# An LSTM cell from pairs and a plain sum, with unread matmuls beside the recurrence

## The edit

The gates are put in the order i, f, g, o, three of them in one bank and o in another, with 8 steps a bank instead of 16. The first tanh now takes i, f and g into one tile whose fourth part is the cell; one VectorE operation makes both terms, (tanh i + 1) g and (tanh f + 1) c, and a plain sum replaces the scan. Besides, products that nobody reads go into spare columns of a bank not yet filled: in the encoder two before each last group of four and two or five behind it, in the decoder two and 10 or 13 in steps 2 to 18 of each 32.

```diff
+STEPS = 8
+SLOT_GATE = (I_, F_, G_, O_)
+QUIET = (2, 19)
+def pe_idle(nc, m, spare, count):
+    for _ in range(count):
+        nc.tensor.matmul(spare, m.ident16[:], m.xs[:, COLS:COLS + P], start=False, stop=True, skip_group_check=True)
+def pe_gates(nc, pe, m, c, n, h_hi, h_lo, ifg, o, spare, between):
+    z = (ifg[:, 0, :], ifg[:, 1, :], ifg[:, 2, :], o)
     pe.wait_ge(c.s_hi, n + 1)
     for w in (m.u_lo[c.d], m.u_hi[c.d]):
-        for g in range(4):
-            nc.tensor.matmul(z[g], w[:, g, :], h_hi, start=False, stop=False, skip_group_check=True)
+        for k, g in enumerate(SLOT_GATE):
+            nc.tensor.matmul(z[k], w[:, g, :], h_hi, start=False, stop=False, skip_group_check=True)
+    pe_idle(nc, m, spare, between)
     pe.wait_ge(c.s_lo, n + 1)
...
+        if g == G_:
+            last.then_inc(c.s_z_ifg, 1)
+    last.then_inc(c.s_z_o, 1)
+def act_gates(nc, act, c, n, ifg, o):
+    act.wait_ge(c.s_z_ifg, n + 1)
+    nc.scalar.activation(c.ifg_cell[:, 0:3, :], ifg, ACT.Tanh, scale=1.0 / Z_SCALE).then_inc(c.s_t_ifg, 1)
+    act.wait_ge(c.s_z_o, n + 1)
+    nc.scalar.activation(c.tanh_o[:], o, ACT.Tanh, scale=1.0 / Z_SCALE).then_inc(c.s_t_o, 1)
...
-    nc.vector.scalar_tensor_tensor(c.planes[:, 0:2, :, 1], c.tanh_fi[:], 1.0, c.cell_one[:], ALU.add, ALU.mult
+    nc.vector.scalar_tensor_tensor(c.terms[:], c.ifg_cell[:, 0:2, :], 1.0, c.ifg_cell[:, 2:4, :], ALU.add, ALU.mult
...
-    nc.vector.tensor_tensor_scan(pairs(c.scanned[:]), pairs(c.planes[:, 1]), pairs(c.planes[:, 0]), 0.0,
-                                 ALU.mult, ALU.add).then_inc(c.s_scan, 1)
+    nc.vector.tensor_tensor(c.twice_cell[:], c.terms[:, 0, :], c.terms[:, 1, :], ALU.add).then_inc(c.s_twice, 1)
...
 # encoder, TensorE
+                        spare = m.bank[4 * d + 2 * (1 - q % 2)][:, HALF - P:]
+                        pe_gates(nc, pe, m, ch[d], step, h[d][0][:], h[d][1][:], *at(d, step), spare, 2)
+                        if s % 2 == d and q + 1 < CHUNKS:
+                            fill(d, q + 1, s // 2)
+                            pe_idle(nc, m, spare, 2)
+                        else:
+                            pe_idle(nc, m, spare, 5)
 # decoder, TensorE
                         for j, start in tiles:
                             pe_part(j, start + step)
+                        if QUIET[0] <= step < QUIET[1]:
+                            pe_idle(nc, m, m.bank[2 * (1 - q % 2)][:, HALF - P:], 10 if s % 2 else 13)
```

More of the change, by code:

```diff
@@ L34 @@
 HALFCH = COLS // 2
+STEPS = 8
+CHUNKS = T // STEPS
+SLOT_GATE = (I_, F_, G_, O_)
 BIAS_MIX = 12 * H + D + E
@@ L44, in tools, with gate_banks @@
             lambda name: ctx.enter_context(nc.semaphore(name)))
+def gate_banks(m, k):
+    ifg = m.bank[k][:, 0:STEPS * 3 * B].rearrange("p (t g b) -> p t g b", t=STEPS, g=3)
+    return ifg, m.bank[k + 1][:, 0:STEPS * B].rearrange("p (t b) -> p t b", t=STEPS)
 class Links:
@@ L699, in __init__ @@
         self.d = d
[L700 to L707, removed]
+        self.ifg_cell = sb(f"ifg_cell_{name}", [P, 4, B], F32)
@@ L708, in __init__ @@
+        self.terms = sb(f"terms_{name}", [P, 2, B], F32)
+        self.twice_cell, self.tanh_o, self.out_gate, self.tanh_cell, self.h = (
+            sb(f"{part}_{name}", [P, B], F32) for part in ("twice_cell", "tanh_o", "out_gate", "tanh_cell", "h"))
+        (self.s_z_ifg, self.s_z_o, self.s_t_ifg, self.s_t_o, self.s_terms, self.s_out_gate, self.s_twice,
          self.s_cell, self.s_tanh_cell, self.s_hi, self.s_h, self.s_lo) = (sem(f"{s}_{name}") for s in (
-             "z_fi", "z_go", "t_fi", "t_go", "terms", "out_gate", "scan", "cell", "tanh_cell", "hi", "h", "lo"))
+             "z_ifg", "z_o", "t_ifg", "t_o", "terms", "out_gate", "twice", "cell", "tanh_cell", "hi", "h", "lo"))
@@ L711, in start @@
     def start(self, nc, own):
[L713 to L723, removed]
+        own.link(nc.vector.memset(self.twice_cell[:], 0.0))
+        nc.vector.memset(self.ifg_cell[:, 3, :], 0.0).then_inc(self.s_cell, 1)
@@ L728, in pe_gates @@
     pe.wait_ge(c.s_lo, n + 1)
[L729 to L740, removed]
+    for k, g in enumerate(SLOT_GATE):
+        last = nc.tensor.matmul(z[k], m.u_hi[c.d][:, g, :], h_lo, start=False, stop=True, skip_group_check=True)
+        if g == G_:
+            last.then_inc(c.s_z_ifg, 1)
@@ L743, in act_cell @@
+    last.then_inc(c.s_z_o, 1)
[4 more added lines that the diff above has]
+    nc.scalar.activation(c.tanh_o[:], o, ACT.Tanh, scale=1.0 / Z_SCALE).then_inc(c.s_t_o, 1)
 def act_cell(nc, act, c, n):
-    act.wait_ge(c.s_scan, n + 1)
-    nc.scalar.activation(c.tanh_cell[:], c.scanned[:, :, 1], ACT.Tanh, scale=0.5).then_inc(c.s_tanh_cell, 1)
+    act.wait_ge(c.s_twice, n + 1)
+    nc.scalar.activation(c.tanh_cell[:], c.twice_cell[:], ACT.Tanh, scale=0.5).then_inc(c.s_tanh_cell, 1)
@@ L748, in dve_terms, with dve_sum @@
 def dve_terms(nc, dve, c, n):
-    dve.wait_ge(c.s_t_fi, n + 1)
+    dve.wait_ge(c.s_t_ifg, n + 1)
     dve.wait_ge(c.s_cell, n + 1)
-    nc.vector.scalar_tensor_tensor(c.planes[:, 0:2, :, 1], c.tanh_fi[:], 1.0, c.cell_one[:], ALU.add, ALU.mult
+    nc.vector.scalar_tensor_tensor(c.terms[:], c.ifg_cell[:, 0:2, :], 1.0, c.ifg_cell[:, 2:4, :], ALU.add, ALU.mult
                                    ).then_inc(c.s_terms, 1)
-def dve_scan(nc, dve, c, n):
+def dve_sum(nc, dve, c, n):
     dve.wait_ge(c.s_terms, n + 1)
-    dve.wait_ge(c.s_t_go, n + 1)
-    pairs = lambda z: z.rearrange("p b two -> p (b two)")
-    nc.vector.tensor_tensor_scan(pairs(c.scanned[:]), pairs(c.planes[:, 1]), pairs(c.planes[:, 0]), 0.0,
-                                 ALU.mult, ALU.add).then_inc(c.s_scan, 1)
@@ L764, in dve_rest @@
-def dve_rest(nc, dve, c, scans):
-    nc.vector.tensor_scalar(c.out_gate[:], c.planes[:, 2, :, 0], 1.0, 0.5 * X_SCALE, ALU.add, ALU.mult
+    nc.vector.tensor_tensor(c.twice_cell[:], c.terms[:, 0, :], c.terms[:, 1, :], ALU.add).then_inc(c.s_twice, 1)
+def dve_rest(nc, dve, c, n, sums):
+    dve.wait_ge(c.s_t_o, n + 1)
+    nc.vector.tensor_scalar(c.out_gate[:], c.tanh_o[:], 1.0, 0.5 * X_SCALE, ALU.add, ALU.mult
                             ).then_inc(c.s_out_gate, 1)
-    dve.wait_ge(c.s_scan, scans)
-    nc.vector.tensor_scalar(c.cell_one[:, 0, :], c.scanned[:, :, 1], 0.5, None, ALU.mult).then_inc(c.s_cell, 1)
+    dve.wait_ge(c.s_twice, sums)
+    nc.vector.tensor_scalar(c.ifg_cell[:, 3, :], c.twice_cell[:], 0.5, None, ALU.mult).then_inc(c.s_cell, 1)
@@ L795, in encoder @@
         h = list(zip(m.enc_hi, m.enc_lo))
-        banks = [[[m.bank[4 * d + 2 * p + j][:].rearrange("p (g t b) -> p g t b", g=2, t=CH) for j in range(2)]
-                  for p in range(2)] for d in range(2)]
+        banks = [[gate_banks(m, 4 * d + 2 * p) for p in range(2)] for d in range(2)]
         def at(d, step):
-            p, s = divmod(step, CH)
-            s = CH - 1 - s if d else s
-            return [z[:, :, s, :] for z in banks[d][p]]
+            q, s = divmod(step, STEPS)
+            ifg, o = banks[d][q % 2]
+            s = STEPS - 1 - s if d else s
+            return ifg[:, s], o[:, s]
         with nc.Block() as block:
@@ L809, in _, with fill @@
             def _(pe):
[L810 to L817, removed]
+                def fill(d, q, k):
+                    g = SLOT_GATE[k]
+                    ifg, o = banks[d][q % 2]
+                    z = ifg[:, :, k, :] if k < 3 else o
+                    first = COLS + STEPS * B * (CHUNKS - 1 - q if d else q)
+                    nc.tensor.matmul(z, m.w_hi[d][:, g, :], m.xs[:, bass.ds(first, STEPS * B)],
+                                     start=(k in (0, 3)), stop=False, skip_group_check=True)
+                    nc.tensor.matmul(z, m.w_lo[d][:, g, :], m.xs[:, bass.ds(first, STEPS * B)],
                                      start=False, stop=False, skip_group_check=True)
@@ L822, in _ @@
                 for d in range(2):
[L823 to L836, removed]
+                    for k in range(4):
+                        fill(d, 0, k)
+                for step in range(T):
+                    q, s = divmod(step, STEPS)
+                    for d in range(2):
+                        spare = m.bank[4 * d + 2 * (1 - q % 2)][:, HALF - P:]
[5 more added lines that the diff above has]
+                            pe_idle(nc, m, spare, 5)
             @block.scalar
@@ L840, in _ @@
                 nc.scalar.activation(hello[:], m.ident[:, 0:1], ACT.Gelu)
[L841 to L847, removed]
+                for n in range(T):
+                    act_cell(nc, act, ch[1], n)
+                    act_gates(nc, act, ch[0], n, *at(0, n))
+                    act_cell(nc, act, ch[0], n)
+                    act_gates(nc, act, ch[1], n, *at(1, n))
                 act_cell(nc, act, ch[1], T)
@@ L857, in _ @@
                 nc.vector.memset(h[0][1][:], 0.0).then_inc(ch[0].s_lo, 1)
-                nc.vector.memset(ch[1].h[:], 0.0).then_inc(ch[1].s_scan, 1)
```

(44 more changed lines are left out.)

## The program it belongs to

```python
def step(carry, xw):                       # 1024 steps, one after the other; batch 16, hidden size 128
    h, c = carry
    z = xw + h @ U
    i, f, g, o = jnp.split(z, 4, axis=-1)
    i, f, g, o = sigmoid(i), sigmoid(f), tanh(g), sigmoid(o)
    c = f * c + i * g
    h = o * jnp.tanh(c)
    return (h, c), h
h_fwd = lstm(x @ Wf + bf, Uf)              # encoder: two directions over the tokens
h_bwd = lstm(x @ Wb + bb, Ub, reverse=True)
latent = concatenate([h_fwd, h_bwd])
dec = lstm(broadcast(latent) @ Wd + bd, Ud, return_sequences=True)   # decoder: the same input at each step
return dec @ Wo + bo                       # then residual, layernorm, experts
```

## The kernel as it stood

| what | value |
|---|---|
| measured, median of 3 (lowest, highest) | 4297.12 us (4296.41, 4299.64) |
| the profiled execution's own time, and its span | 4298.29 us, 4296.5 us |
| busy: PE, weight loads, VectorE, ScalarE | 3358.3, 2057.4, 3339.2, 1759.9 us |
| granted clock of TensorE, 1000 to 1800 us (encoder) | 0.50 |
| same, 3000 to 3500 us (decoder) | 0.70 |
| starts of the forward hidden state in the encoder | 1000.02, 1001.84 us |
| starts of the cell's tanh in the decoder, clock 0.50 | 3002.05, 3003.80, 3005.55, 3007.30, 3009.63, 3011.38, 3013.52, 3015.84, 3017.80 us |
| same, clock 1.00 | 3019.53, 3021.27, 3023.00, 3024.74, 3026.47 us |

### One profiled run, no edit

One profiled execution on the slowest core, in us unless ns is written; L12 is line 12 of the kernel. 1 busy time (PEld: TensorE's weight loads), 2 busy tenths in 40 slices (PEclk: granted clock), 3 DMA queues, 4 the chain that ended last, 5 costly groups with the idle time before them and its releaser, 6 DMA issues. The chain is left out here.

```text
span 4296.5 us, 136120 instructions
## 1 busy us (share of the span) xinstructions
PE 3358.3 (78%) x46409; PEld 2057.4 (48%) x46409; DVE 3339.2 (78%) x23280; ACT 1759.9 (41%) x9834; POOL 86.3 (2%) x131
## 2 busy tenths in 40 slices
PE   6888788888788888888887587777778777777777
PEld 2232366666566666666666344444444444444443
DVE  5767799999999999999999666676666766666675
ACT  3333344444444444444444333333333333333333
POOL 7000000000000000000000000000000000000000
PEclk8888755555555555555555577666776666777667
DMA  3000000000000000000000000000000000000000
GB/s 83 15 20 20 9 3 3 3 3 3 3 3 3 3 3 3 3 3 3 3 3 3 4 5 5 6 6 7 6 5 5 6 7 6 7 5 7 5 7 6
DMA packets 49505, 32.47 MB, mean 8 GB/s; under 512 B 37661, under 2 KB 46877, under 8 KB 48806
## 3 DMA queue, kind: packets, MB, share of 16 engines
q1 hardware_dynamic: 48806, 23.77, 2.1%
HBM read 15.37 MB, written 8.39 MB: 6 GB/s over the span
## 5 line engine op out<-in xcount | busy, mean ns | idle before, releaser
L727 PE MATMUL bank<-enc_hi,u_lo 128*128 128x16 f16 x8192 | 563.4, 179 | 366.8 <-DVE enc_hi L775 363.5
L727 PEld LDWEIGHTS bank<-enc_hi,u_lo 128*128 128x128 f16 x8192 | 377.4, 107 | 729.0 <-DVE enc_hi L775 729.0
L727 PE MATMUL bank<-ring_hi,u_lo 128*128 128x16 f16 x4096 | 275.1, 177 | 443.3 <-DVE ring_hi L775 431.4
L727 PEld LDWEIGHTS bank<-ring_hi,u_lo 128*128 128x128 f16 x4096 | 181.4, 103 | 903.9 <-DVE ring_hi L775 879.3
L730 PE MATMUL bank<-enc_lo,u_hi 128*128 128x16 f16 x8192 | 563.7, 179 | 6.4 <-DVE enc_lo L781 0.2
L752 DVE SCALAR_TENSOR_TENSOR planes_dec<-tanh_fi_dec,cell_one_dec 128x32 f32<-128x32 f32 x1024 | 198.3, 194 | 420.8 <-ACT tanh_fi_dec L738 410.4
L727 PE MATMUL bank<-enc_hi,u_hi 128*128 128x16 f16 x8192 | 520.2, 174 | 0.0
L738 ACT ACTIVATE tanh_fi_dec<-bank 128x32 f32<-128x32 f32 x1024 | 202.5, 198 | 711.9 <-PE bank L730 711.9
L745 ACT ACTIVATE tanh_cell_fwd<-scanned_fwd 128x16 f32<-128x16 f32 x1024 | 222.2, 217 | 519.7 <-DVE scanned_fwd L760 519.7
L745 ACT ACTIVATE tanh_cell_bwd<-scanned_bwd 128x16 f32<-128x16 f32 x1025 | 222.4, 217 | 515.2 <-DVE scanned_bwd L760 515.2
L745 ACT ACTIVATE tanh_cell_dec<-scanned_dec 128x16 f32<-128x16 f32 x1024 | 221.8, 217 | 440.2 <-DVE scanned_dec L760 440.2
(11 more groups left out here) (273 smaller groups left out, 8046.8 us busy)
## 6 DMA issues: line engine op xcount, KB each, us to landing
g_rows<-tok_d_gamma_batched_dram SPq DMA_DIRECT2D x8, 512.0 KB, 6.6
x_rows<-in_x_dram SPq DMA_DIRECT2D x16, 256.0 KB, 3.0
kept_h<-tok_ln_h SPq DMA_DIRECT2D x32, 128.0 KB, 2.1
res<-kept_h SPq DMA_DIRECT2D x32, 128.0 KB
out_dram<-sums SPq DMA_DIRECT2D x32, 128.0 KB
raw_wd<-in_L_attn_Wd_dram SPq DMA_DIRECT2D x2, 256.0 KB
raw_experts<-in_L_ffn_W_dram SPq DMA_DIRECT2D x2, 256.0 KB
raw_u<-in_L_attn_Uf_dram SPq DMA_DIRECT2D x1, 256.0 KB
```

The lines of the kernel that those rows point to most:

```text
L727: nc.tensor.matmul(z[g], w[:, g, :], h_hi, start=False, stop=False, skip_group_check=True)
```

## Forecast, written ahead of the run

It took VectorE's order to bind the encoder slightly tighter than one direction's path before, and the delayed path (about 1.81 us) after; 4297 - 10 + 30 - 54 gave near 4260, forecast 4258 us, range 4170 to 4325.

## On the chip

Run time went down by 2.7%.

The changed kernel took 4179.97 us (median of 4, 4172.61 to 4180.41) beside 4296.76 us for the kernel before: a ratio of 0.9725, with a 95% interval of 0.9708 to 0.9742. It is faster by 117 us. The forecast was faster by 39 us; the direction held and the size did not. Executions of one kernel differ by up to 11 us, and the profiled ones took 4298.29 us before and 4172.61 us after, so stretches of the profiles add up to 126 us and not to 117.

A forecast was written before the change was run, and what follows sets the result against it.

The forecast's parts named there:

- Two unread products delay the last group by 0.05 to 0.06 us: Encoder and decoder: two spare 128-column products ahead of the last group, about 0.06 us apiece, start it 0.05 to 0.06 later.
- the encoder's gain at 10 us: Encoder: a direction then needs about 1.81 us instead of 1.82, so only some 10 us are gained.
- 0.005 for the cell: Encoder path: plain sum saves 0.055 us; against it one more product costs 0.03 and the wider tanh about 0.02.
- 4297 - 10 + 30 - 54: Whole kernel: time before, less encoder gain, plus decoder delay, less expert-step gain, in us; written as near 4260.
- the slack: Encoder: the tanh's reader on VectorE starts about 0.06 us later than it could, as VectorE's order binds slightly tighter.
- Alone the cell change is nearly neutral: Encoder path: the plain sum's 0.055 us is nearly offset by waiting for a third gate (0.03) and 48 columns (0.02).
- the 0.86 us per half-step that the order would allow: Encoder: VectorE's instruction order alone would allow 0.86 us per half-step, 96 us less in all.
- the clock matters little to the recurrence: Recurrent products hardly care about the clock: a decoder step lasts 1.75 us at the low level, 1.73 at the high.
- 54 us from the expert steps: Decoder: kept at the high clock, expert steps lose about 1.7 us in each 32 steps, some 54 us over 31 bodies.
- 30 us for the delay: Decoder: the last group's delay costs about 0.055 us in 17 steps of 32, 30 us in all.

## Review

### Why the prediction was right in direction and wrong in size

**The main cause: in the encoder VectorE's order set the pace, and the new cell relieves it.** With the new cell alone, without one unread product and with the clock at 0.50, the kernel took 4196.3 us against 4291.1: 95 us, where the whole change gave 117. With the unread products alone and the old cell, at clock 1.00, it took 4275.8, 15 us less. The parts, in us of the profiled executions (the encoder from its first to its last tanh of the forward cell, the same for the decoder's cell):

| | clock in the encoder | encoder | decoder |
|---|---|---|---|
| before | 0.50 | 1884.1 | 1868.0 |
| the cell alone | 0.50 | 1798.0 | 1851.5 |
| the unread products alone | 1.00 | 1884.0 | 1854.0 |
| both | 1.00 | 1800.2 | 1827.4 |
| both, the two products in front of the last group of four moved behind it | 1.00 | 1782.6 | 1836.9 |

The two directions alternate in the fixed order of VectorE's instructions. Before, a half-step was 0.40 us from one direction's hidden state to the other's scan, and 0.51 us from the scan through the cell's tanh to the next hidden state. That makes 0.91 us, the measured half-step. The product that reads a direction's first tanh started right behind the other direction's hidden state, 0.10 us after that tanh had ended; where VectorE does wait for a tanh, it starts 0.03 us after its end. So the path of one direction had 0.07 us to spare in each round.

The plain sum takes 0.05 us out of the order in each half-step, 0.10 us in a round. The path of one direction gets only 0.01 us shorter, because the first tanh starts 0.03 us later (it waits for a third gate) and takes 0.01 us longer. An undisturbed round therefore fell from 1.81 to 1.74 us and not to the 1.71 that the order alone would allow: now the path binds too. In the changed kernel the product of the backward direction waits for its tanh, and its half-step takes 0.88 us; the forward one follows the order and takes 0.855. Of 16 rounds before, 12 took 1.81 us and four 1.90 to 1.98; after the change all take 1.74 to 1.77, which makes 0.082 us a round on average, the 84 us. Why the four long ones shrank as well was not taken apart.

**"Two unread products delay the last group by 0.05 to 0.06 us" is the step that failed: the delay was three times too large.** The forecast put a round at 1.81 us and the encoder's gain at 10 us. It does not write that sum out; 1.82 us, less the 0.06 us that VectorE starts later than it could, less 0.005 for the cell, plus 0.055 for the delay gives it. (Its whole sum, 4297 - 10 + 30 - 54, is 4263; it was written as near 4260 and forecast as 4258.) So the delay was to eat the slack that the cell sets free. Measured, it is 0.017 us a round: with the two unread products moved behind the last of the three groups of four products, in front of which they stand, the encoder took 17.6 us less. The two products do start the third group 0.03 us later (0.324 us behind the first instead of 0.293), but the tanh then follows 0.258 us later instead of 0.271 (medians between 1000 and 2000 us). Two smaller terms went the same way: the slack was 0.07 us and not 0.06, and the higher clock, put at nothing in this sum, gave 0.015. With these three the forecast's own sum is 1.82 - 0.07 - 0.005 - 0.015 + 0.017, or 1.75 us a round; 1.74 was measured.

**"Alone the cell change is nearly neutral" holds for the path of one chain, not for the encoder.** The decoder has one chain, and with the cell alone its steps 8 to 17 went from 1.758 to 1.742 us. The encoder fell by 86 us with the same edit, since there the order had held it. The forecast names the 0.86 us per half-step that the order would allow, but it prices no encoder without the delay.

**That the clock matters little to the recurrence was right, but little is not nothing.** With the old cell the encoder stayed within 0.1 us when the clock rose from 0.50 to 1.00; that shows only that VectorE's order held it. With the new cell it took 1798.0 us at 0.50 without unread products, and 1782.6 at 1.00 with none in front of the third group: 15.4 us, or 0.015 us a round. With two in front it took 1800.2, so in the change as made the delay and the clock cancel. The starts of four 16-column products lie 25 ns apart at the high level and 27 ns at the low one. The Trainium skill, in "TensorE: Matmul & The Clock Gate" (section "Wait — 56ns, not 53.3ns?"), says that start to start never drops below about 25 ns however few the columns; this trace agrees.

**The decoder: 24 us forecast, 41 us in the profiled executions, from other terms.** The forecast had 54 us from the expert steps (those in which TensorE also works on the experts' long products), less 30 us for the delay. The delay came at a third of its size: the decoder's steps 8 to 17, which have unread products, take 1.743 us, and 1.725 with the two products moved behind the third group; the cell and the clock together give back more than that, since before they took 1.758. The steps 18 to 31 of each 32 fell from 26.44 to 24.64 us (this and the following are means over the bodies 3 to 29 of 0 to 31), of which 0.19 came with the cell alone, and so 1.6 with the clock (forecast 1.7). What was not seen is the step behind step 2. Its 13 unread products stand behind two long expert products and keep the next step's products waiting. The timeline of the kernel after shows it:

```profile
2420.62 1.07 PE L1086 MATMUL bank<-hid,w 128*64 128x512 f32 x2
...
2421.62 0.73 PEld L728 LDWEIGHTS bank<-xs,ident 128*128 128x128 f16 x13 [0.81 <-issue]
...
2421.69 0.18 DVE L784 TENSOR_TENSOR ring_hi<-out_gate_dec,tanh_cell_dec 128x16 f16<-128x16 f32 x1
...
2422.36 0.25 PE L737 MATMUL bank<-ring_hi,u_lo 128*128 128x16 f16 x4
```

The first product comes 0.67 us behind the hidden state instead of 0.24. That step takes 2.40 us instead of 1.81: 2.23 in the 24 bodies in which the clock stays near 1.00 there, 3.76 in the three in which it does not. Without the 15 unread products of step 2 it took 1.88 us, and yet the kernel took 4196.6 us: the decoder's clock averaged 0.92 instead of 0.97, and steps 18 to 31 took 25.86 us. The trace shows that this loss is the clock's. Steps 18 to 31 of two bodies of the kernel after, with the clock behind the busy times:

```profile
3369.43:3393.54 24.11, 21.12 (x233) 9.88 (x230) 14.15 (x99) 11.05 (x50) 0.00 (x0) 1.00 0.01 2
2850.23:2876.39 26.16, 24.23 (x233) 10.42 (x230) 14.16 (x99) 11.05 (x49) 0.00 (x0) 0.80 0.01 2
```

Where the clock stays at 1.00 (to two digits) through these steps they take 24.15 us on average, in the kernel after as in the one without the products of step 2; where it falls within them they take 24.8 to 26.5. It stays in 15 of the 27 bodies of the kernel after, and in 3 of 27 without them. Why those products decide it is not settled.

**What stays open.** In the profiled executions the decoder gained 16.5 us with the cell alone and 14.0 us with the unread products alone, but 40.6 us with both. The clock explains most of the excess: with the old cell it stayed at 1.00 through steps 18 to 31 in one body of 27, where they took 24.28 us, and their mean was 25.40 us instead of 24.64. Whether the excess is lasting is not shown: the profiled execution of the unread products alone was the slowest of six (4284.27 us, median 4275.75), that of both the fastest of four (4172.61, median 4179.97), and by the medians the halves gave 95 and 15 us where both gave 111 to 117 (beside the two medians of the kernel before, 4291.12 and 4296.76).

### What to carry to other kernels

When two chains share an engine in a fixed order, add up that engine's cycle and the path of one chain, each by itself: the longer of the two binds. A shorter instruction in the order pays until the path binds (here 0.07 of the 0.10 us that the order lost in a round), and a later input costs nothing until the slack is used. Before paying for a higher matmul clock, look at the length of a step at both levels: here it was worth 0.015 us of 1.74 in the recurrence, and 2 us of 26 where long products stand. A filler between two groups costs what it shifts the reader of the result, not what it shifts the start of the next group. When two effects can cancel, run them apart: the time with both and with neither was the same here (1800.2 and 1798.0 us).

### What the runs showed of the hardware

Products placed ahead of a waiting group delayed its start by 0.03 us and its result by 0.02 (medians of the encoder at clock 1.00): the group behind them ran closer together, with 27 ns from its first start to its second, where it was 39 ns for a group that TensorE had to wait for. An unread 128-column product at clock 1.00 adds 0.057 us in a row of 13, from (0.90 - 0.219) / 12, where the row of 13 took 0.90 us and one 0.219.
